# Masked attention over 64 graphs: the values product turned round, into four 32-column parts with a ones product for the row sums

## The diff under test

The probabilities of a head become the moving operand (128 columns) and the 32 value columns of that head the stationary one; each head's product goes to 32 partitions of its own in PSUM. Four more products with a stationary of ones give the row sums, repeated over each head's 32 partitions. VectorE takes the reciprocal of 128 x 128 elements and multiplies; TensorE turns the result back, into the same PSUM bank; VectorE adds `x1` (it was GpSimd), one slot later than before. `x1` gets a ring of four in place of three, the buffers are laid out anew, and the second norm's steps move by a slot.

```diff
-        v_aug = early[:, 10 * BANK:16 * BANK].rearrange("p (r b h w) -> p r b h w", r=3, b=GB, h=HEADS)
+        v = early[:, 6 * BANK:15 * BANK].rearrange("p (n c) -> p n c", c=BANK)[:, 0:9:3]
...
-        rec = sb("rec", [128, 2, HEADS])
+        rec = sb("rec", [128, 2, T])
+        ones = sb("ones", [128, HD])
...
 # GpSimd
-                if slot_exists(g, b, 4):
...
-                    nc.gpsimd.tensor_tensor(y[:, ring, of(slot)], attended[:, b % 2],
-                                            x1[:, ring, of(slot)], ALU.add).then_inc(y_made, 1)
...
 # VectorE
+                if slot_exists(g, b, 5):
...
+                    dve.wait_ge(turned_made, seen(g.times(GB, b - 4)))
...
+                    nc.vector.tensor_tensor(y[:, back % 3, of(slot)], bank[:, WEIGHED + m, of(2)],
+                                            x1[:, back % 4, of(slot)], ALU.add).then_inc(y_made, 1)
                 if slot_exists(g, b, 4):
                     m, done = b % 2, g.times(GB, b - 3)
                     dve.wait_ge(weighed_made, seen(done))
...
-                    nc.vector.reciprocal(rec[:, m], weighed[:, :, HD]).then_inc(rec_made, 1)
+                    nc.vector.reciprocal(rec[:, m], bank[:, WEIGHED + m, of(1)]).then_inc(rec_made, 1)
                     dve.wait_ge(rec_made, seen(done))
...
-                    nc.vector.tensor_tensor(attended[:, m].rearrange("p (h w) -> p h w", h=HEADS),
-                                            weighed[:, :, 0:HD],
-                                            rec[:, m].rearrange("p (h o) -> p h o", o=1).broadcast_to([128, HEADS, HD]),
+                    nc.vector.tensor_tensor(attended_t[:, m], bank[:, WEIGHED + m, of(0)], rec[:, m],
                                             ALU.mult).then_inc(attended_made, 1)
...
 # TensorE
-                    pe.wait_ge(attended_made, seen(g.times(GB, b - 4)))
+                    pe.wait_ge(y_made, seen(g.times(GB, b - 4)))
                     for h in range(HEADS):
-                        nc_last = nc.tensor.matmul(bank[:, WEIGHED + m, of(h, VW)], by_head(prob_t[:, m])[:, h],
-                                                   v_aug[:, ring, slot, h], start=True, stop=True)
-                    nc_last.then_inc(weighed_made, 1)
+                        nc.tensor.matmul(bank[of(h, HD), WEIGHED + m, of(0)], v[:, ring, slot * D + h * HD:slot * D + (h + 1) * HD],
+                                         by_head(prob_t[:, m])[:, h], start=True, stop=True)
+                    for h in range(HEADS):
+                        last = nc.tensor.matmul(bank[of(h, HD), WEIGHED + m, of(1)], ones[:],
+                                                by_head(prob_t[:, m])[:, h], start=True, stop=True)
+                    last.then_inc(weighed_made, 1)
+                if slot_exists(g, b, 4):
+                    m = b % 2
+                    pe.wait_ge(attended_made, seen(g.times(GB, b - 3)))
+                    nc.tensor.transpose(bank[:, WEIGHED + m, of(2)], attended_t[:, m], ident[:]).then_inc(turned_made, 1)
```

More of the change, by code:

```diff
@@ L66, in gnn_lstm_attention @@
     LATER_STEP = (GATE_F, GATE_I, GATE_G, GATE_O)
-    VW = 64
     TILE_GRAPHS = {1: 4, 2: 8, 3: 8, 4: 16}
@@ L167, in gnn_lstm_attention @@
         x1_t = part(early, 3, 1)[:, 0]
-        x1 = part(early, 4, 3)
-        q_t = part(early, 7, 3)
-        v_aug = early[:, 10 * BANK:16 * BANK].rearrange("p (r b h w) -> p r b h w", r=3, b=GB, h=HEADS)
+        x1 = early[:, 4 * BANK:14 * BANK].rearrange("p (n c) -> p n c", c=BANK)[:, 0:10:3]
+        q_t = early[:, 5 * BANK:14 * BANK].rearrange("p (n c) -> p n c", c=BANK)[:, 0:9:3]
+        v = early[:, 6 * BANK:15 * BANK].rearrange("p (n c) -> p n c", c=BANK)[:, 0:9:3]
         k_exp = early[:, 16 * BANK:28 * BANK].rearrange("p (r h c) -> p r h c", r=3, h=HEADS)
@@ L176, in gnn_lstm_attention @@
         y = part(late, 6, 3)
-        attended = part(late, 9, 1)[:, 0].rearrange("p (n c) -> p n c", c=D)
+        attended_t = part(late, 9, 1)[:, 0].rearrange("p (n c) -> p n c", c=D)
         out_tile = part(late, 11, 3)
@@ L263, in gnn_lstm_attention @@
         attended_made = counter("attended_made")
+        turned_made = counter("turned_made")
         y_made = counter("y_made")
@@ L476, in lstm_step @@
                 if s.p == SKIPS and pair.number == 0:
-                    share = 18 * BANK // (2 * SKIPS)
-                    at = 10 * BANK + (2 * s.k + s.stream) * share
+                    share = 12 * BANK // (2 * SKIPS)
+                    at = 16 * BANK + (2 * s.k + s.stream) * share
                     nc.gpsimd.memset(early[:, at:at + share], 0.0).then_inc(ones_made, 1)
                     if s.last and s.stream == 1:
-                        pool.wait_ge(ones_made, 2 * SKIPS)
-                        nc.gpsimd.memset(v_aug[:, :, :, :, HD:HD + 1], 1.0).then_inc(ones_made, 1)
+                        nc.gpsimd.memset(ones[:], 1.0).then_inc(ones_made, 1)
             pool.wait_ge(wqk_hi_made, 1)
@@ L539, in attention_slot @@
                                             graphs_apart(seq_lo[:, cols].bitcast(F32)), ALU.add).then_inc(hsum_made, 1)
-                if b == 1 and exists(g, 2):
+                if b == 2 and exists(g, 2):
                     inverse_deviation(1, g.times(1, -1))
@@ L549, in attention_slot @@
                     pool.wait_ge(x1t_made, seen(g.times(1, 0)))
-                    if g.number >= 1:
-                        pool.wait_ge(y_made, seen(g.times(GB, -1)))
+                    if g.number >= 2:
+                        pool.wait_ge(y_made, seen(g.times(GB, -GB)))
                     alone(pool)
-                    normalize(0, x1[:, g.ring(3, 2)], resid, None, range(GB - 1))
-                if slot_exists(g, b, 4):
-                    ring, slot = ring_back(g, b, 4)
-                    pool.wait_ge(attended_made, seen(g.times(GB, b - 3)))
-                    nc.gpsimd.tensor_tensor(y[:, ring, of(slot)], attended[:, b % 2],
-                                            x1[:, ring, of(slot)], ALU.add).then_inc(y_made, 1)
-                if b == 2 and exists(g, 2):
+                    normalize(0, x1[:, g.ring(4, 2)], resid, None, range(GB - 1))
+                if b == 3 and exists(g, 2):
                     pool.wait_ge(shift_made[1], seen(g.times(1, -1)))
@@ L567, in attention_slot @@
                 if b == 3 and exists(g, -2):
-                    if g.number >= 1:
-                        pool.wait_ge(y_made, seen(g.times(GB, 0)))
                     alone(pool)
-                    normalize(0, x1[:, g.ring(3, 2)], resid, x1_made, range(GB - 1, GB))
+                    normalize(0, x1[:, g.ring(4, 2)], resid, x1_made, range(GB - 1, GB))
             lstm_phase(pool, lstm_step, attention_slot, POOL_SLOTS_AFTER)
@@ L810, in attention_slot @@
                     shift_of(0, g.times(1, 3))
+                if slot_exists(g, b, 5):
+                    m, slot = (b - 5) % 2, (b - 5) % GB
+                    back = (g.number * GB + b - 5) // GB
+                    dve.wait_ge(turned_made, seen(g.times(GB, b - 4)))
+                    if b == 1:
+                        dve.wait_ge(out_made, seen(back - 2))
+                    nc.vector.tensor_tensor(y[:, back % 3, of(slot)], bank[:, WEIGHED + m, of(2)],
+                                            x1[:, back % 4, of(slot)], ALU.add).then_inc(y_made, 1)
                 if slot_exists(g, b, 4):
@@ L813, in attention_slot @@
                     dve.wait_ge(weighed_made, seen(done))
-                    weighed = bank[:, WEIGHED + m, 0:HEADS * VW].rearrange("p (h w) -> p h w", h=HEADS)
-                    nc.vector.reciprocal(rec[:, m], weighed[:, :, HD]).then_inc(rec_made, 1)
+                    nc.vector.reciprocal(rec[:, m], bank[:, WEIGHED + m, of(1)]).then_inc(rec_made, 1)
                     dve.wait_ge(rec_made, seen(done))
-                    dve.wait_ge(y_made, seen(g.times(GB, b - 5)))
-                    nc.vector.tensor_tensor(attended[:, m].rearrange("p (h w) -> p h w", h=HEADS),
-                                            weighed[:, :, 0:HD],
-                                            rec[:, m].rearrange("p (h o) -> p h o", o=1).broadcast_to([128, HEADS, HD]),
+                    nc.vector.tensor_tensor(attended_t[:, m], bank[:, WEIGHED + m, of(0)], rec[:, m],
                                             ALU.mult).then_inc(attended_made, 1)
@@ L833, in attention_slot @@
                                             negate=True).then_inc(max_made, 1)
-                if b == 0 and exists(g, 2):
+                if b == 1 and exists(g, 2):
                     if g.number <= NG:
@@ L847, in attention_slot @@
                     moments_of(0, resid, g.times(1, 3))
-                if b == 2 and g.number >= NG:
+                if b == 3 and g.number >= NG:
                     dve.wait_ge(shift_made[1], seen(g.number - 1))
@@ L867, in attention_slot @@
                         dve.wait_ge(weighed_made, seen(g.times(GB, -8)))
```

(14 more changed lines are left out.)

## The computation

```python
x = _layernorm(x + L0_gnn(x, adj, ...))          # graph convolutions and LSTMs
qkv = (x @ W).reshape(B, T, 3, 4, 32).transpose(2, 0, 3, 1, 4)
q, k, v = qkv[0], qkv[1], qkv[2]
mask = jnp.where(adj == 0, -jnp.inf, 0.0)
scores = jnp.einsum('bhid,bhjd->bhij', q, k) / np.sqrt(32) + mask
attn = jax.nn.softmax(scores, axis=-1)
out = jnp.einsum('bhij,bhjd->bhid', attn, v)     # back to (B, T, 128)
x = _layernorm(x + out)
```

## The kernel as it stood

| | before |
|---|---|
| median of 3 runs | 552.85 us (551.91 to 552.87) |
| the profiled execution, its own time | 553.04 us |
| its span in the trace | 551.3 us |
| TensorE matmuls busy (PE) | 513.7 us, 93% |
| VectorE busy (DVE) | 412.4 us, 75% |
| ScalarE busy (ACT) | 379.0 us, 69% |
| GpSimd busy (POOL) | 298.3 us, 54% |
| mean granted TensorE clock | 0.984 of full speed |

### Its profile

The page is one execution under the profiler, slowest core; times in us unless marked ns, Lnnn a source line. Parts: engine busy times, 40 slices in busy tenths (PEclk is TensorE's granted clock), DMA queues, the critical chain, the costliest instruction groups (busy, mean ns, idle before and its releaser), DMA issues. The chain is left out here.

```text
span 551.3 us, 9302 instructions
## 1 busy us (share of the span) xinstructions
PE 513.7 (93%) x2884; PEld 417.4 (76%) x2884; DVE 412.4 (75%) x949; ACT 379.0 (69%) x796; POOL 298.3 (54%) x395
## 2 busy tenths in 40 slices
PE   5999999699999899999999988899999999999994
PEld 4888888477777889988877866577777777777773
DVE  1466668877878777676767686688888888888886
ACT  1678777566775667567556545787878888888783
POOL 1245556763233332233536365458878888887755
PEclk9999999889999999999999998899999999999998
DMA  5511200000000000000000000001111111211001
GB/s 155 152 58 40 58 20 0 21 0 1 0 1 0 2 1 1 0 2 1 0 2 0 21 0 19 20 22 38 40 40 38 40 39 51 63 42 39 20 21 57
DMA packets 29951, 15.54 MB, mean 28 GB/s; under 512 B 944, under 2 KB 29904, under 8 KB 29904
## 3 DMA queue, kind: packets, MB, share of 16 engines
q1 hardware_dynamic: 29408, 14.62, 9.1%
q10 hardware_dynamic: 496, 0.34, 0.3%
HBM read 10.76 MB, written 4.19 MB: 27 GB/s over the span
## 5 line engine op out<-in xcount | busy, mean ns | idle before, releaser
L589 ACT ACTIVATE late<-bank,gate_bias 128x512 f32<-128x512 f32 (+1 forms) x252 | 144.2, 639 | 31.4 <-PE bank L943 29.2
L474 POOL TENSOR_TENSOR seq_lo<-late,seq_hi 128x512 fp32r<-128x512 f32 (+1 forms) x36 | 44.6, 1240 | 104.3 <-DVE seq_hi L745 104.3
L889 PE MATMUL bank<-seq_hi,wih_hi 128*128 128x512 f32 (+1 forms) x252 | 96.0, 381 | 1.7 <-ACT late L589 1.5
L894 PE MATMUL bank<-seq_lo,wih_hi 128*128 128x512 f32 (+1 forms) x252 | 94.6, 375 | 2.5 <-POOL seq_lo L500 2.5
L648 ACT ACTIVATE late<-late,neg_max 128x128 f32<-128x128 f32 x256 | 81.3, 391 | 21.4 <-DVE neg_max L832 21.3
L890 PE MATMUL bank<-seq_hi,wih_lo 128*128 128x512 f32 (+1 forms) x252 | 94.2, 374 | 0.0
L595 ACT ACTIVATE late<-late 128x512 f32<-128x512 f32 (+1 forms) x72 | 41.9, 582 | 67.1 <-DVE late L731 38.5
L474 POOL TENSOR_TENSOR state_lo<-late,state_hi 128x512 fp32r<-128x512 f32 (+1 forms) x36 | 44.1, 1225 | 67.8 <-DVE state_hi L745 67.8
L740 DVE SCALAR_TENSOR_TENSOR late<-late 128x512 f32<-128x512 f32 (+1 forms) x72 | 53.7, 745 | 31.9 <-ACT late L595 21.5
L727 DVE SCALAR_TENSOR_TENSOR late<-late 128x512 f32<-128x512 f32 (+1 forms) x72 | 57.6, 800 | 18.5 <-ACT late L589 18.0
L1014 PE MATMUL bank<-early 128*128 128x512 f32 x128 | 66.7, 603 | 0.0
(11 more groups left out here) (94 smaller groups left out, 1022.4 us busy)
## 6 DMA issues: line engine op xcount, KB each, us to landing
early<-in_x SPq DMA_DIRECT2D x32, 256.0 KB, 2.9
out_x<-late SPq DMA_DIRECT2D x16, 256.0 KB, 2.2
early<-in_L_gnn_Wih SPq DMA_DIRECT2D x1, 768.0 KB, 5.1
early<-in_L_gnn_Whh SPq DMA_DIRECT2D x1, 768.0 KB, 6.8
early<-in_L_gnn_Wih SPq DMA_DIRECT2D x1, 256.0 KB, 3.0
wqkv<-in_L_gnn_W ACTq DMA_DIRECT2D x1, 192.0 KB, 4.9
w<-in_L_gnn_Wg ACTq DMA_DIRECT2D x1, 64.0 KB, 2.5
adj_nat<-in_adj SPq DMA_DIRECT2D x1, 64.0 KB, 2.1
```

What stands on the lines that cost most here:

```text
L474: nc.gpsimd.tensor_tensor(lo, shaped(state[:, s.stream], s.p), hi.bitcast(F32), ALU.subtract).then_inc(state_lo_made, 1)
L589: nc.scalar.activation(gates[:, s.stream, gate, 0:COLS[s.p]], bank[:, gates_at(s, pair) + gate, 0:COLS[s.p]], ACT.Tanh, bias=gate_bias[:, ...
L889: nc.tensor.matmul(dst, hi, x_hi, start=start, stop=False)
L894: return nc.tensor.matmul(dst, hi, x_lo, start=False, stop=stop)
```

## Timing with the edit

Run time went up by 9.9%.

The changed kernel takes 607.01 us (605.79 to 608.49) against 552.38 us, both the median of four runs: 1.0988 times as long, interval 1.0964 to 1.1011, or 54.6 us more.

A forecast was written before the change was run, and what follows sets the result against it. The prediction took TensorE to bound the attention part. It put +52 us, the middle of +25 and +80 us for TensorE's added work, on the old kernel's time, with VectorE's +46 us not added: 605 us, range 562 to 635.

The forecast's parts named there:

- The step that TensorE sets the pace, so that its time goes nearly one to one into the end: Attention part: TensorE's matmuls are busy 12.20 of a 12.54 us period, so its time per graph goes nearly fully into the end.
- The step that sixteen passes and a turn take 1.23 to 2.09 us, and the middle of the two, +52 us: TensorE's new products and transpose replace 0.84 us per graph: +25 us if parts overlap in pairs, +80 us in a row.
- its way to a faster kernel: TensorE's four column parts wholly side by side, 0.23 us less per graph, reciprocal cheap: 545 us, under one chance in ten.
- The step beside it, that VectorE at 1 us for the reciprocal would cost +46 us on its own: VectorE, with the sum with x1 and a 1 us reciprocal, would need 15.4 us a period, +46 us.
- The step that the relief of GpSimd is off the path: The sum with x1 leaves GpSimd for VectorE; the time GpSimd saves was claimed not to count; no size given.
- The total of 605 us: Predicted time of the whole changed kernel, range 562 to 635 us, with slower at 0.88.

## Afterwards

### Why the time grew, and where the prediction was right and wrong

**The main cause is VectorE's wide reciprocal; a shorter lead of TensorE over VectorE is the second.** The row sums now lie on 128 x 128 elements, so the reciprocal went from 4 columns at 0.173 us to 128 at 0.948 us per graph. Added alone to the old kernel, such a reciprocal cost 33.1 us; replaced by a copy in the new one, it gave 35.1 us back; with a reciprocal of that size done beside the copy, at a place where nothing waits for it, the new kernel again took 605.2 us. The second cause is a wait. The weighed sum may overwrite its PSUM bank only once the result two graphs back has been turned and added to `x1`, at the head of VectorE's slot of the same number; before, the divide one slot earlier was enough. The change also put both norms' statistics into one slot, just ahead. Those two orderings, made in the old kernel with no work added, cost 22.1 us.

33.1 and 22.1 make 55.2, and measured were 54.6 us, but this does not split the loss: the two were never run together, and the changed kernel has more in it. There VectorE sets the pace. Against the old kernel with only the wide reciprocal added (busy 13.96 of 14.56 us in a period), VectorE is busy 0.72 us more in a period of 15.77 us, about what the sum with `x1` adds (four times 0.19 us from its start to that of the next instruction), and it stands 0.49 us more, once a period, for the transposed `x1` that TensorE and ScalarE hand it. The falls of TensorE's clock told in the last section come on top, some 5 us by an estimate from the trace. So behind the reciprocal the rest is VectorE's sum with `x1`, waits and the clock; how much of it each one costs beside the reciprocal was not tried.

- *The step that TensorE sets the pace, so that its time goes nearly one to one into the end.* Right for the kernel before (12.20 busy of 12.54 us), and it fails after: TensorE is busy 12.11 of 15.77 us. VectorE, 14.68 of 15.77, had taken over.
- *The step that sixteen passes and a turn take 1.23 to 2.09 us, and the middle of the two, +52 us.* Wrong, and this is the step that carried the forecast of 605 us. From start to start they take 0.74 us where nothing holds them up, less than the old product's 0.84, since the four column parts run side by side: eight passes in 0.25 us, where a product over the whole array takes 0.99 us for eight. The product of full width that makes `v` was the wrong row to price them by. Going over to the parts seems to add 0.09 us, so TensorE's gain is nearly nil. The forecast had parts side by side, at 0.61 us, only in its way to a faster kernel, under one chance in ten; on TensorE that came close, but it also needed a reciprocal as cheap as the multiply (0.29 us). The Trainium skill, "TensorE: Matmul & The Clock Gate" (section "Measured speedup vs the span model"), has three column parts 2.38 times faster; this trace agrees that such parts overlap, 0.99 against 0.25 us, with four.
- *The step beside it, that VectorE at 1 us for the reciprocal would cost +46 us on its own.* The mechanism was right, and with 0.948 us so was the size of the instruction; this was the cause that should have carried the sum, and it was set beside it. Its work was put too high: 4 x 1.12 us more, with the sum with `x1`, made 15.4 us a period; VectorE is busy 14.68, since an instruction begins before the last has ended (the sum with `x1` lasts 0.28 us and the next begins after 0.19). The waits were left out, and with them the period is 15.77 us. The Trainium skill, "VectorE: DVE Perf Modes" (section "First, the fixed hardware budget"), gives the reciprocal a repeat count of eight; read as eight cycles a column at that page's 0.96 GHz this was an estimate of 1.07 us, and measured is 0.948.
- *The step that the relief of GpSimd is off the path.* GpSimd's time is (10.11 to 8.43 us, no gain), but the step missed what came with the move: the sum with `x1` now reads the PSUM bank itself and holds it for longer. In the old kernel the tighter wait alone cost 12.0 us, with the statistics moved 22.1 us. Nothing in the prediction named a wait.
- *The total of 605 us.* That it came within 2 us of 607.0 is luck: +52 us from TensorE's work stood where VectorE's work, a wait and the clock belonged.

Left open: with a copy for the reciprocal and the second norm's statistics back in their slot, the new kernel is still 7.1 us above the old one. The tighter wait remains in it (0.5 us at the longest), as do VectorE's sum with `x1` and the wide copy; they were not told apart.

### What to carry to other kernels

Turning a product round changes the shape of everything that follows it: a reciprocal of 4 columns became one of 128, on VectorE, which had 1.64 us of a 12.54 us period to spare, and that outweighed a product that was no slower with twice as many passes. Price a step on every engine that its result passes, with the bound of the next engine beside it. And when a result stays in a PSUM bank for one more step, count in slots how far the writer may run ahead of the reader: one slot less cost 12.0 us here, and 22.1 with two sets of statistics in the slot ahead, with no work added anywhere.

### What the runs showed of the hardware

The reciprocal on VectorE costs by the column: 173 ns for 4 columns and 948 ns for 128 are (948 - 173) / 124 = 6.25 ns for each more, if the way between the two is straight, where a copy of 128 columns takes 281 ns in all. It took 943 ns on other data from SBUF as well, so neither reading PSUM nor those values set it.

TensorE's granted clock fell in some periods of the changed kernel. In one of them TensorE had stood still for 1.86 us when the weighed sum began at 461.73 us, and for 0.45 us once more before it turned a result back (L1044):

```profile
461.73 0.43 PE L1035 MATMUL bank<-late,early 128*32 128x128 f32 x8 [1.86 <-DVE late L809]
...
462.83 0.33 PE L1044 MATMUL bank<-ident,late 128*128 128x128 f32 x1 [0.45 <-DVE late L816]
462.99 1.60 PE L1007 MATMUL bank<-early 128*128 128x512 f32 x2
```

Busy time by window after it: window, length, then PE, PEld, DVE, ACT, POOL (instructions), the granted clock, DMA share, GB/s.

```profile
461.50:463.00 1.50, 0.82 (x18) 0.58 (x19) 1.47 (x4) 1.45 (x4) 1.20 (x2) 1.00 0.00 0
463.00:463.50 0.50, 0.50 (x2) 0.19 (x2) 0.47 (x2) 0.39 (x1) 0.00 (x0) 0.80 0.00 0
463.50:466.50 3.00, 3.00 (x23) 1.60 (x22) 2.93 (x8) 1.88 (x5) 2.03 (x5) 0.50 0.00 0
466.50:467.00 0.50, 0.50 (x4) 0.50 (x5) 0.50 (x2) 0.03 (x1) 0.50 (x2) 0.78 0.00 0
467.00:467.50 0.50, 0.50 (x7) 0.50 (x6) 0.50 (x2) 0.50 (x2) 0.50 (x3) 1.00 0.00 0
```

From 463.5 to 466.5 us the clock is at half, 1.2 GHz, and L1007's two passes last 1.60 us where they take 1.02 at 2.4 GHz. In the next period TensorE stood for 1.87 us at the same place, and the clock stayed at 1.00, so such a wait does not bring a fall each time:

```profile
478.34 0.43 PE L1035 MATMUL bank<-late,early 128*32 128x128 f32 x8 [1.87 <-DVE late L809]
```

Four periods in a row, columns as above:

```profile
451.76:467.53 15.77, 12.69 (x113) 8.27 (x112) 14.68 (x42) 10.71 (x27) 8.43 (x15) 0.89 0.12 34
467.53:484.15 16.62, 12.95 (x118) 8.33 (x118) 14.83 (x42) 10.62 (x27) 8.42 (x15) 1.00 0.11 34
484.15:499.92 15.77, 12.11 (x115) 7.94 (x114) 14.68 (x42) 10.60 (x27) 8.43 (x15) 1.00 0.12 35
499.92:515.69 15.77, 12.69 (x113) 8.27 (x112) 14.67 (x42) 10.70 (x27) 8.42 (x15) 0.89 0.12 34
```

The long period stands behind the one with the fall. So it is throughout: of the ten periods from 402.78 to 564.74 us, the five behind a period with a fall last 16.60 to 16.67 us, the other five 15.76 or 15.77. In the period from 467.53 us VectorE waits 1.2 us for what TensorE makes, in the one from 484.15 us 0.5. So a fall costs about 0.85 us, and the six long periods between 386 and 565 us together some 5 of the 54.6 us. This is an estimate from one trace; it was not tried by itself. From 380 to 540 us the granted clock was 1.00 throughout in the kernel before, in the changed kernel with the copy, and in the old kernel with the wide reciprocal added; in the changed kernel itself it was 0.94 on average.
